# Two moves in VectorE's order inside a trip of a hybrid block: the third norm's h ahead of the first maxima, the rest of queries and keys ahead of a unit that waits for tanh

## The edit

The change reorders VectorE's instructions in `trip` and nothing else: the same instructions run, on the same tiles. `normalise(3, b - 1, ...)`, which makes the third norm's h and waits for GpSimd's rstd, goes ahead of `row_max(b, 0)`. `rest1(b + 1)`, a subtraction over queries and keys, goes ahead of the fifth unit of the second network, which waits for tanh.

```diff
             def trip(b, odd, rec=True, load=True):
+                normalise(3, b - 1, x3[1 - odd])
                 row_max(b, 0)
-                normalise(3, b - 1, x3[1 - odd])
                 hidden(0, b + 1, (4,))
                 row_max(b, 1)
                 hidden(0, b + 1, (5,))
@@
                 part0(b + 1)
                 if rec:
                     low(1, b + 2)
-                hidden(1, b - 1, (4,))
                 rest1(b + 1)
-                hidden(1, b - 1, (5,))
+                hidden(1, b - 1, (4, 5))
                 part1(b + 1)
                 hidden(1, b - 1, (6, 7))
                 part2(b + 1)
```

## What the kernel has to compute

```python
x = x + _L0_attn_a_ref(_layernorm(x), ...)   # diagonal complex recurrence over 256 steps, 32 states, skip D * x
x = x + _L0_ffn_ref(_layernorm(x), ...)      # ternary weights: silu(x @ up.T) * (x @ gate.T) @ down.T, width 1024
x = x + _L0_attn_b_ref(_layernorm(x), ...)   # causal attention, 16 heads of 16, with biases
x = x + _L0_ffn_ref(_layernorm(x), ...)      # the same feed-forward weights again
...
# x is 8 x 256 x 256 in float32; _layernorm has no gain and no bias
```

## The kernel as it stood

| | |
|---|---|
| median of 3 runs | 411.98 us |
| the profiled execution | 412.73 us, span 411.0 us |
| TensorE matmul (PE) busy | 378.5 us, 92% |
| VectorE (DVE) busy | 348.2 us, 85% |
| GpSimd (POOL) busy | 196.5 us, 48% |
| ScalarE (ACT) busy | 175.8 us, 43% |
| chain that ended last | PE 39%, DVE 32%, issue 11%, POOL 7%, ACT 5%, DMA 3% |

### Its profile

The page is one execution under the profiler, slowest core; times in us unless marked ns, Lnnn a source line. Parts: engine busy times, 40 slices in busy tenths (PEclk is TensorE's granted clock), DMA queues, the critical chain, the costliest instruction groups (busy, mean ns, idle before and its releaser), DMA issues.

```text
span 411.0 us, 8766 instructions
## 1 busy us (share of the span) xinstructions
PE 378.5 (92%) x3205; PEld 286.0 (70%) x3205; DVE 348.2 (85%) x691; ACT 175.8 (43%) x290; POOL 196.5 (48%) x256
## 2 busy tenths in 40 slices
PE   5898988788999999999999999999999989988987
PEld 2365666556876787768876887778776867565575
DVE  7889798968988998899998998899888865987655
ACT  3873151271339242743258133924274226603523
POOL 5217345165417752576418641776247332921623
PEclk9899999999999999999999999999999999999999
DMA  6900194077006410371009310660038001810000
GB/s 190 341 6 2 30 121 54 9 93 88 2 2 88 70 53 2 52 106 51 0 2 128 51 26 1 81 74 27 2 50 107 28 2 28 120 37 2 2 28 26
DMA packets 23092, 22.39 MB, mean 54 GB/s; under 512 B 2963, under 2 KB 22547, under 8 KB 23059
## 3 DMA queue, kind: packets, MB, share of 16 engines
q1 hardware_dynamic: 23062, 21.99, 31.0%
HBM read 7.08 MB, written 2.10 MB: 22 GB/s over the span
## 4 chain that ended last, share of the span: by engine, by line
PE 39%; DVE 32%; issue 11%; POOL 7%; ACT 5%; DMA 3%; SPq 1%; DVEq 0%; POOLq 0%; ACTq 0%
PE ffn_ps L1225 10%; PE ffn_side L1238 6%; DVE nmax L865 5%; PE att_ps L1250 4%; DVE nmax L868 4%; POOL pexp L436 4%; PE att_side L1342 3%; PE att_side L1329 3%; DVE up L795 3%; PE att_ps L1257 3%; DVE h L747 3%; DVE hid L800 2%; ACT pexp L581 2%; DMA k_even<-parts 2%; POOL hid_lo L418 2%
## 5 line engine op out<-in xcount | busy, mean ns | idle before, releaser
L418 POOL TENSOR_TENSOR hid_lo<-hid,hid_hi 128x512 f16<-128x512 f32 x63 | 74.0, 1177 | 77.4 <-ACT hid_hi L554 63.0
L549 ACT ACTIVATE th<-ffn_ps,k_tanh 128x512 f32<-128x512 f32 x64 | 44.4, 694 | 83.5 <-PE ffn_ps L1225 60.8
L436 POOL TENSOR_SCALAR_AFFINE_SELECT pexp<-pexp 128x512 f32<-128x512 f32 x64 | 53.7, 865 | 21.9 <-ACT pexp L581 21.9
L795 DVE SCALAR_TENSOR_TENSOR up<-th,ffn_ps 128x512 f32<-128x512 f32 x64 | 43.4, 678 | 16.6 <-ACT th L549 16.6
L554 ACT CAST hid_hi<-hid 128x512 f16<-128x512 f32 x60 | 37.6, 626 | 32.6 <-DVE hid L800 17.8
L581 ACT ACTIVATE pexp<-att_ps 128x1024 f32<-128x1024 f32 x64 | 48.9, 826 | 5.0 <-PE att_ps L1306 5.0
L800 DVE SCALAR_TENSOR_TENSOR hid<-up,ffn_ps 128x512 f32<-128x512 f32 x64 | 43.9, 686 | 6.2 <-PE ffn_ps L1225 2.1
L1238 PE MATMUL ffn_side<-wd_q,hid_hi 128*128 128x256 f16 x192 | 43.5, 273 | 1.9 <-DVE wd_q L984 1.5
L393 POOL TENSOR_SCALAR vs<-mv 128x2 f32<-128x2 f32 x32 | 6.5, 204 | 78.0 <-DVE mv L741 51.1
L1238 PE MATMUL ffn_side<-wd_q,hid_lo 128*128 128x256 f16 x192 | 43.4, 272 | 0.0
L865 DVE TENSOR_REDUCE nmax<-att_ps 128x4 f32<-128x1024 f32 x30 | 36.6, 1220 | 1.7 <-PE att_ps L1274 1.6
(11 more groups left out here) (222 smaller groups left out, 888.5 us busy)
## 6 DMA issues: line engine op xcount, KB each, us to landing
w_f<-parts SPq DMA_DIRECT2D x48, 128.0 KB, 4.7
q_even<-parts SPq DMA_DIRECT2D x24, 128.0 KB, 4.2
k_even<-parts SPq DMA_DIRECT2D x24, 128.0 KB, 5.3
xin<-in_x SPq DMA_DIRECT2D x8, 256.0 KB, 2.8
out<-x SPq DMA_DIRECT2D x7, 256.0 KB, 2.1
w_f<-in_w_up SPq DMA_DIRECT2D x1, 1024.0 KB, 8.3
w_f<-in_w_gate SPq DMA_DIRECT2D x1, 1024.0 KB, 10.5
w_f<-in_w_down SPq DMA_DIRECT2D x1, 1024.0 KB, 13.0
```

What stands on the lines that cost most here:

```text
L418: g.tensor_tensor(hid_lo[:, 2 * u:2 * u + 2], hid[:, u % 2], hid_hi[:, 2 * u:2 * u + 2], ALU.subtract).then_inc(s_hlo[f], 1)
L436: g.affine_select(out=blocks, in_=blocks, compare_op=ALU.is_ge, fill=0.0, base=0, pattern=[[0, HG], [1, P]], channel_multiplier=-1).then_i ...
L549: a.activation(th[:, u % 2], ffn_ps[2 * u % 3][:, :], ACT.Tanh, scale=k_tanh[:, 0:1]).then_inc(s_th[f], 1)
L795: v.scalar_tensor_tensor(up1[:, u % 2], th[:, u % 2], 1.0, ffn_ps[k % 3][:, :], ALU.add, ALU.mult).then_inc(s_up1[f], 1)
```

## Forecast, written ahead of the run

VectorE was taken to bound a trip's early part, TensorE's matmuls the rest. A loss of 6.1 to 6.6 us, less 0 to 0.1 a trip and perhaps 1 once, gave 418.0 us, range 415.5 to 419.5.

## Timing with the edit

Change in run time: +1.1%.

The changed kernel takes 417.09 us, the median of 4 runs (416.34 to 417.89), against 411.81 us for the kernel before on the same chip. The ratio is 1.0111, with a 95% interval of 1.0074 to 1.0149.

The account below looks back on a forecast made before the run.

Parts of the forecast that it names:

- h would wait for rstd: Early in a trip, before the first maxima: VectorE waits until 191.82 for GpSimd's rstd, 1.43 us in place of 0.41.
- The loss would be paid in full: From first maxima to turned maxima: VectorE's delay passes through whole, 1.0 to 1.1 us in six trips, 6.1 to 6.6.
- The second move: Late in a trip: the 2.19 us subtraction fills the tanh wait, gaining 0 to 0.1 us, perhaps 1 once in the sixth.
- The other side: Second half of trips: VectorE, not TensorE, paces it; 1.30 us gained a trip, 7.8 against 6.4 lost, about 410.5 us.

Follow-up runs that it names:

- this move alone: Against the kernel before, only the third norm's h put ahead of the first maxima on VectorE, the subtraction left in place: 419.14 us against 412.18, ratio 1.0181.
- the second move alone: Against the kernel before, only the subtraction over queries and keys put ahead of the unit that waits for tanh: 409.96 us against 412.18, ratio 0.997.

## Afterwards

### Why the prediction was right, and which term was too small

The main cause: VectorE takes its instructions in order, and with h ahead of the first maxima it stands still until GpSimd has made rstd, 1.47 us in a middle trip, where it had stood 0.41 us for scores. TensorE's second scores then wait 0.83 us for those maxima, where they had waited for nothing. The stretch from the output projection to the next turned maxima grew by 1.0 us in each of four trips, by 1.2 in the first and 1.4 in the sixth, 6.56 us in all.

- **h would wait for rstd.** Right. Forecast was an idle time of 1.43 us and measured 1.47 in the middle trips. With this move alone the kernel took 419.14 us against 412.18 us. With rstd put ahead of the low half in GpSimd's loop, and VectorE in the changed order, the wait went in five of the six trips, their early halves became 4.71 us shorter, and the kernel took 411.77 us against 411.80; the changed kernel takes 417.09 against 411.81. The same kind of move on GpSimd under VectorE's old order gained nothing (412.68 against 412.18 us; the four middle trips as long as before), so it is the wait that it removes.
- **The loss would be paid in full, 1.0 to 1.1 us in each of six trips, 6.1 to 6.6 us.** Right in sum, 6.56 us in the profiled execution, and in part by luck. The four middle trips lost 0.98 to 1.00 us, a little less than counted. The first and the sixth lost 1.19 and 1.41 us: there the maxima had waited for no scores before, so no 0.41 us came off h's wait of 1.17 and 1.38 us, which the forecast, with six equal trips, did not see. What is paid nearly in full is the waiting that VectorE gained (1.06 us, of which 0.99 was paid), not the delay of the maxima, 1.70 us with h's own time: TensorE had some 0.7 us in hand there.
- **The second move would gain 0 to 0.1 us a trip, and 1 us once in the sixth.** This term was mis-sized. It gained 0.33 us in a middle trip and 1.8 to 2.2 us over six, by the trace that it is set against, with nothing special in the sixth (0.26). Forecast was that VectorE's earlier units would only wait for TensorE later, and for the most part they do: waiting ahead of the transposed heads rose from 1.5 to 8.6 us while waiting for tanh fell from 16.6 to 9.4 us. What was missed is that the moved subtraction took 2.20 us beside GpSimd's low half and takes 1.22 us at its new place, and that it had held up a mask that TensorE waits for (1.63 us, now 1.08): 0.21 of the 0.33 us stand at that place. The other 0.12 us stand at the next matmuls, which had started only 0.06 us after VectorE's unit was done. With the second move alone trips are 44.24 us long instead of 44.57, and the kernel took 409.96 us against 412.18, an interval that just includes no change.
- **The other side, 7.8 us gained by filling every tanh wait.** It did not come: of 1.30 us of idle time a trip, 0.33 us reached the end.
- **The total, 418.0 us in a range of 415.5 to 419.5.** The measured 417.09 us lies inside; the forecast is 0.9 us too high, and the second term, which gave 1.8 to 2.2 us where at most 1.6 were counted (6 x 0.1 + 1), lies on that side.

On the page "SBUF — State Buffer", section "Who interferes with whom", the Trainium skill says that a VectorE instruction with two inputs in SBUF contends with a GpSimd instruction that reads SBUF, that the ports the two share are an exclusive lock, and that the order of issue decides which of them blocks. The trace of the kernel before agrees: the subtraction that issued 0.04 us after the low half ended 1.07 us after it, near the 1.22 us that it takes alone, and the mask behind both ended 0.50 us after the subtraction, near its own 0.63 us.

The division of the 0.33 us into 0.21 and 0.12 is read from start times in the traces; no run took the mask apart from VectorE's earlier unit, so that these two are its causes is argued and not shown.

### What to carry to other kernels

Before an instruction is moved up on an engine that works in order, look up when its input is ready, on the engine that makes it and behind what: here 0.41 us of idle time was to be filled by an instruction whose input came 1.4 us after the engine was free. Time saved on an engine counts only up to the next place where it waits for another engine's fixed work. Compare an instruction's length with its quickest copy elsewhere: 2.20 against 1.22 us is hidden waiting that no list of waits shows, and it can hold up the other engine as well.

### What the runs showed of the hardware that was not expected

- Some instructions of VectorE and GpSimd take longer when they run side by side: the subtraction of 128x1024 from 1.22 to 2.20 us, a mask from 0.63 to 1.63 us, h (two instructions) from 0.73 to 1.33 us beside one low half and to 1.97 and 2.42 us beside two. The time stands in the busy columns of both engines, so VectorE's busy time fell by 4.9 us over the change with the same 691 instructions.
- One idle stretch of TensorE of 3.01 us was followed by a granted clock of 0.50, its 1.2 GHz level, and matmuls spaced 0.21 us in place of 0.11; maxima that came 1.7 us later than in the changed kernel ((104.07 - 95.89) - (102.56 - 96.07), from the output projection's start to the first maxima) so cost 3.2 us in that trip. In the changed kernel TensorE's shorter waits at the same place (1.4 us at most) were followed by none: the granted clock there is 1.00.
